# The taps of a 5x5 depthwise convolution: summed in a PSUM bank in 12 slots of a band instead of in an SBUF buffer in 19

**Profiler page.** The page is one execution under the profiler, slowest core; times in us unless marked ns, Lnnn a source line. Parts: engine busy times, 40 slices in busy tenths (PEclk is TensorE's granted clock), DMA queues, the critical chain, the costliest instruction groups (busy, mean ns, idle before and its releaser), DMA issues.

```text
span 13707.8 us, 498669 instructions
## 1 busy us (share of the span) xinstructions
PE 10759.4 (78%) x187900; PEld 8101.4 (59%) x187900; DVE 9356.9 (68%) x13829; ACT 8473.2 (62%) x17364; POOL 7025.2 (51%) x6167
## 2 busy tenths in 40 slices
PE   3678888888888888888888888888888888842888
PEld 2356666666666666666666666666666666631666
DVE  6558776776767677676767767676776767732854
ACT  1356666666666666666666666666666666631676
POOL 0035555545455554545555454555545454566467
PEclk8789999999999999999999999999999999976998
DMA  4244444445444444544444454444444444421444
GB/s 129 58 98 116 116 116 119 116 108 121 112 114 117 114 117 108 122 113 115 114 119 117 106 124 111 114 116 120 117 112 120 110 116 117 116 65 37 108 127 111
DMA packets 1847018, 1516.69 MB, mean 111 GB/s; under 512 B 1006688, under 2 KB 1381984, under 8 KB 1841568
## 3 DMA queue, kind: packets, MB, share of 16 engines
q1 hardware_dynamic: 1834468, 1474.31, 43.3%
q0 software_dynamic: 9216, 2.38, 0.2%
HBM read 1297.68 MB, written 178.25 MB: 108 GB/s over the span
## 4 chain that ended last, share of the span: by engine, by line
issue 33%; PE 21%; POOLq 18%; POOL 8%; DVEq 6%; DVE 5%; ACT 5%; SPq 2%; DMA 1%; ACTq 0%
POOLq L687 10%; POOLq L689 6%; PE windows L1024 4%; PE bank_small L982 4%; PE bank_small L1035 3%; DVEq L1509 3%; DVEq L1458 2%; POOL gbuf L758 2%; POOL wy L678 2%; PE windows L998 2%; PE bank_scores L901 1%; POOL val L691 1%; DVE ol L1510 1%; PE bank_post L955 1%; POOL prod L686 1%
## 5 line engine op out<-in xcount | busy, mean ns | idle before, releaser
L1571 DVE TENSOR_TENSOR prod<-windows,wy 128x640 f32<-128x640 f32 x4032 | 3294.9, 819 | 2345.9 <-PE windows L998 1642.4
L686 POOL TENSOR_TENSOR prod<-prod 128x768 f32<-128x768 f32 x1344 | 2459.8, 1830 | 3697.7 <-DVE prod L1571 3691.0
L1024 PE MATMUL windows<-fx,hats 64*64 64x80 f32 x129024 | 3317.1, 243 | 355.3 <-DVE valt L1560 123.4
L1024 PEld LDWEIGHTS windows<-fx,hats 64*64 64x64 f32 x129024 | 2662.2, 139 | 1578.2 <-issue 1492.8
L1233 ACT ACTIVATE hats<-hats,cst 128x512 f32<-128x512 f32 x4032 | 2867.5, 711 | 85.4 <-DMA hats<-sample_columns 51.7
L1510 DVE SCALAR_TENSOR_TENSOR ol<-xpad,lepw,ol 128x448 f32<-128x448 f32 x2688 | 2701.7, 1005 | 248.7 <-issue 17.2
L1237 ACT ACTIVATE hats<-hats 128x512 f32<-128x512 f32 x4032 | 2511.5, 623 | 21.3
L688 POOL TENSOR_TENSOR prod<-prod 128x384 f32<-128x384 f32 x1344 | 1588.5, 1182 | 198.0 <-issue 6.8
L982 PE MATMUL bank_small<-wom,ofp 128*128 128x216 f32 x8064 | 1642.6, 360 | 0.0
L1182 ACT ACTIVATE pr<-bank_scores,nmx 128x256 f32<-128x256 f32 x1568 | 656.4, 470 | 1509.4 <-DVE nmx L1488 1509.3
L691 POOL TENSOR_TENSOR val<-prod 128x384 f32<-128x384 f32 x1344 | 1407.4, 1047 | 270.1 <-issue 232.8
(11 more groups left out here) (193 smaller groups left out, 13176.2 us busy)
## 6 DMA issues: line engine op xcount, KB each, us to landing
hats<-sample_columns SPq DMA_DIRECT2D x2688, 336.0 KB
ksel<-k_windows SPq DMA_DIRECT2D x3136, 32.0 KB
vsel<-v_windows SPq DMA_DIRECT2D x3136, 32.0 KB
fx<-map_columns SPq DMA_DIRECT2D x64, 420.0 KB
xpad<-in_x SPq DMA_DIRECT2D x17, 1568.0 KB, 11.3
q_windows<-qb SPq DMA_DIRECT2D x112, 224.0 KB, 3.0
k_windows<-kb SPq DMA_DIRECT2D x112, 224.0 KB, 3.2
v_windows<-vb SPq DMA_DIRECT2D x112, 224.0 KB, 3.2
```

The lines of the kernel that those rows point to most:

```text
L686: pool.tensor_tensor(v[:, :, 0:n], v[:, :, 0:n], v[:, :, n:2 * n], ALU.add)
L1024: last[h] = pe.matmul(o[m], hat[:, m], fx[XP * h:XP * h + XP, g, row:row + WR, :].rearrange("p r c -> p (r c)"), start=True, stop=True)
L1571: dve.tensor_tensor(o, x, w.unsqueeze(3).to_broadcast([128, 2, CP * WR, CG]), ALU.mult).then_inc(s_wm, 1)
```

**Timings so far.**

- median of 3 runs: 13,684.42 us (13,674.05 to 13,690.25)
- the profiled execution's own time: 13,709.62 us
- its span: 13,707.8 us
- TensorE busy: 10,759.4 us (78%)
- VectorE busy: 9,356.9 us (68%)
- ScalarE busy: 8,473.2 us (62%)
- GpSimd busy: 7,025.2 us (51%)
- mean granted TensorE clock: 0.905 of full speed
- the 24 later taps of each band (L1510): 2,701.7 us in 2,688 instructions

**Computes.**

```python
kv_sel = jax.vmap(lambda t, i: t[i])(kv_pix, idx)          # 4 of 49 windows for each window
att = jax.nn.softmax(einsum(q_pix * SCALE, k_sel), axis=-1)
o = _unwin(einsum(att, v_sel))
v_img = kv[..., QK:].transpose(0, 3, 1, 2)
lepe = _dwconv(v_img, lepe_w, lepe_b).transpose(0, 2, 3, 1)   # 5x5, one filter per channel
o = (o + lepe) @ wo_w + wo_b
xh = xh + o
z = _ln(xh, ln2_g, ln2_b)
z = gelu(z @ mlp_w1 + mlp_b1) @ mlp_w2 + mlp_b2
xh = xh + z
```

**Modification.** The sum of the taps is kept in the first 448 columns of `bank_post` instead of in `ol`. So that the bank is free, the taps lie in the 12 slots between the last step of one band's post chain and the first of the next, with two or three in a slot. The add of the attention's output reads the bank and writes `ol`; the wait for the projection of the band before, which reads `ol`, moves from the first tap to this add.

```diff
+LSL = BSL - 9                      # BSL = 21
 def lepe_taps(n):
-    m = n - (P0 - BSL + 2)
-    if m < 0:
+    m = n - (P0 - LSL)
+    b, j = m // BSL, m % BSL
+    if m < 0 or b >= NB or j >= LSL:
         return None, ()
-    b, j = m // BSL, m % BSL
-    last = BSL - 2
-    if b >= NB or j >= last:
-        return None, ()
-    return b, range(25 * j // last, 25 * (j + 1) // last)
+    return b, range(25 * j // LSL, 25 * (j + 1) // LSL)
...
 def lepe(i, b, k):
-    olv = ol[:].rearrange("p (r c) -> p r c", c=W)
+    olv = bp[:, 0:BAND].rearrange("p (r c) -> p r c", c=W)
...
     if k == 0:
+        dve.drain()
         if b == 0:
             dve.wait_ge(s_vc, cnt(i, NB, NB))
-        else:
-            dve.wait_ge(s_po, cnt(i, 8 * NB, 8 * (b - 1) + 2))
...
 def post(i, b, k):
     if k == 0:
         dve.drain()
-        olr = rows_of(b)(ol[:])
-        dve.tensor_tensor(olr, olr, win(ob[b % 2][:]), ALU.add).then_inc(s_ol, 1)
+        if b:
+            dve.wait_ge(s_po, cnt(i, 8 * NB, 8 * (b - 1) + 2))
+        dve.tensor_tensor(rows_of(b)(ol[:]), rows_of(b)(bp[:, 0:BAND]), win(ob[b % 2][:]),
+                          ALU.add).then_inc(s_ol, 1)
```

**Effect.** The edit saved 1.5% of the run time.

The changed kernel takes 13,467.82 us (median of 4 runs, 13,454.7 to 13,485.3) against 13,680.56 us before, beside it: 213 us less, a ratio of 0.9845 with a 95% interval of 0.9828 to 0.9862. The profiled execution's span is 13,483.5 us, 224 us shorter than before.

A forecast was written before the change was run, and what follows sets the result against it. VectorE was taken to bound the dense slots, the post chain's hops the others. 1.5 us longer there against 4.5 us given back makes 3 us less a band, about 340 us over 112 bands: 13,350 us, 8 in 10 between 13,050 and 13,660.

The forecast's parts named there:

- A tap would take about 690 ns and VectorE lose 850 us: Taps on VectorE: 1,005 ns falls to about 690, as the residual add's 684; 0.31 us x 2,688 = 850 us less busy.
- The chain's slots would lose 9 us of VectorE's work for each band and give back half, 4.5 us: Post chain's nine slots: all taps leave, about 9 us less VectorE work; half counted, 4.5 us, since they await TensorE and ScalarE.
- The slots between the chains would hold 33 us of VectorE's work in place of 32 and take 1.5 us longer: A band's 12 other slots: all 25 taps there, 33 us of VectorE work for 32, plus nine 0.09 us gaps: 1.5 us longer.
- the balance: VectorE's work in the 12 slots: 32.1 - 16.4 + 25 x 0.69 = 33 us, with about 16 taps there before.
- 3 us a band, times 112: Whole run: 1.5 us longer in the 12 slots against 4.5 us given back, 3 us less a band, about 340 us less.
- The strongest way to the other side: Taps stay 0.95 us: dense slots grow some 7 us, chain returns 4, about 14,020 us; chance of slower by over 0.2%: 0.11.

**Why the prediction was right or wrong.**

The main cause, measured: the kernel is faster because a tap with its sum in PSUM no longer waits for GpSimd. With the taps in the same 12 slots, the sum in SBUF took 14,165 us and the sum in PSUM 13,468. Against the kernel before that ran beside each, the first is 473 us slower and the second 213 us faster, so the sum in PSUM is worth about 685 us there. The other half of the change, putting 25 taps into 12 slots in place of 19, costs: alone it is those 473 us, from 13,693 to 14,165. The gain of 213 us is what is left of the 685.

*A tap would take about 690 ns and VectorE lose 850 us.* Right: 689 ns and 851 us. The taps with two SBUF inputs ranged from 683 to 2,316 ns, and what stretches them is GpSimd. In the first round of the kernel before GpSimd does nothing between 480 and 740 us, and 138 taps take 94.45 us there, 684 ns each with both inputs in SBUF. Over the whole trace before, the 1,427 taps that overlap no GpSimd instruction took 683 to 689 ns, and the 1,261 that overlap one took 1,368 on average; in the changed kernel 1,492 taps overlap one, and they took 687 to 692. With the taps in the same 12 slots and under the same GpSimd add of 1.82 us, two taps took 3.31 us with the sum in SBUF and 1.45 us with it in PSUM. The kernel before shows the order in detail: GpSimd's add runs from 6,684.28 to 6,686.10, and the tap that starts at 6,684.63 ends at 6,686.59, half a microsecond after the add. The same holds for all 536 taps that began under this add: at the median they ended 0.48 us after it. (The first line is all engines from 480 to 740 us, GpSimd's 0.00 the last of the five; the second is the taps alone there.)

```profile
480.00:740.00 260.00, 168.96 (x1659) 100.86 (x1657) 163.28 (x283) 97.62 (x173) 0.00 (x0) 0.78 0.25 59
...
480.00:740.00 260.00, 94.45 (x138) 0.78 0.25 59
...
6684.28 1.82 POOL L686 TENSOR_TENSOR prod<-prod 128x768 f32<-128x768 f32 x1 [3.23 <-DVE prod L1571]
6684.63 1.96 DVE L1510 SCALAR_TENSOR_TENSOR ol<-xpad,lepw,ol 128x448 f32<-128x448 f32 x1
```

The Trainium skill states this in "SBUF — State Buffer", section "Who interferes with whom": "A DVE instruction with two SBUF inputs contends with a GpSimd instruction that reads SBUF", and one with at most one SBUF input, outside the two-port modes, does not. The trace agrees on both, with 2,316 ns at most for a tap of the first kind and 693 ns for one of the second.

*The chain's slots would lose 9 us of VectorE's work for each band and give back half, 4.5 us.* This is the step that failed. Nine taps did leave the chain's slots, but one of them was the first tap, of about 0.5 us, and two came after the residual add that ends the chain. So between the add that starts the chain and its end lay six later taps of 6.1 us, and VectorE's busy time there fell from 20.5 to 14.1 us. The chain gave back 1.4 us (31.5 to 30.1), less than a quarter of that. With no later taps in the whole program it took 31.5 us. VectorE's work had only filled idle time: its idle time in a chain rose from about 11 to 16 us. What does set the chain's length is not separated: TensorE is busy 25.6 of its 30.1 us, and the hops between TensorE and ScalarE take their time.

*The slots between the chains would hold 33 us of VectorE's work in place of 32 and take 1.5 us longer.* The place was right, the size and the sign were off: the stretch got 1.0 us shorter (41.3 to 40.3). That VectorE binds it shows when the taps alone are changed in the 12 slots: 35.0 us without the later taps, 40.3 with their sum in PSUM, 47.5 with it in SBUF. But the balance took 16 taps as those before where 18 lay between the chains, with the two after the residual add, and left out the add at the end of the taps, which the change shortened from 1.51 to 0.62 us. VectorE's busy time in the stretch fell from 37.6 to 35.4 us. The granted clock of TensorE was higher too, 0.961 in these stretches against 0.938 before, and 0.932 against 0.909 in the chains; what part of the 1.0 and the 1.4 us that is, no run separates.

*3 us a band, times 112.* That this came close is luck: the two errors nearly cancelled, and the chain and the stretch after it gave 1.4 + 1.0 = 2.4 us where 3 were forecast. Nor do all 112 bands count: only six of an image's seven have a chain beside the next band's taps, and the first round, which the forecast did not set apart, lost. It runs no deformable layer, so its taps never waited for GpSimd, and now they can't overlap with the chain. From the first add to the last residual add of that round the kernel before took 293.5 us and the changed one 322.6; the taps in 12 slots with the sum in SBUF took 314.1, so some 9 us of the loss came with the bank, and why stays open. The second image's first add comes 35 us later. Over the run: 15 rounds x 6 x 2.4 = 218 us less, 35 us more in the first round, and 45 us less in what is left of the other rounds (not traced to a cause), which makes 228 against 224 in the spans; the last two, again by luck, nearly cancel. The forecast was 13,350 us; the measured 13,468 lies in the range.

*The strongest way to the other side, that writing and rereading one PSUM bank makes a tap take 0.95 us,* did not happen: 687 to 693 ns, with 0.09 us of gap ahead of a tap before and after (248.7 and 231.4 us / 2,688). Only the first tap of a band, a `tensor_scalar`, got longer by writing the bank: 747 ns, where it took 504 at the median in SBUF.

**What to carry to other kernels.**

Look at the spread of a group and not only at its mean: a VectorE operation whose shortest is 683 ns and longest 2,316 is waiting for something inside its own time, and the same operation with an input in PSUM tells what it would cost without GpSimd. Then ask what the new buffer forces: here the bank belongs to the post chain, so the taps had to leave slots in which VectorE had idle time for slots in which it is the limit, and 473 of the 685 us gained were paid for that. What a move of work is worth is read from which engine is idle where it goes, not from how busy the slots are that it leaves.

**What the runs showed of the hardware.**

A VectorE operation with a single SBUF input was not free of GpSimd either: `tensor_scalar` from SBUF to SBUF took 514 ns at its median and up to 2,179, 822 on average. That was with the 24 later taps of a band in this form, their sum left out, in the old 19 slots. One that began 0.01 us after GpSimd's add of 1.83 us took 2.06 us:

```profile
6513.67 1.83 POOL L686 TENSOR_TENSOR prod<-prod 128x768 f32<-128x768 f32 x1 [4.52 <-DVE prod L1570]
6513.68 2.06 DVE L1510 TENSOR_SCALAR ol<-xpad,lepw,cols 128x448 f32<-128x448 f32 x1
```

In the first round, where GpSimd is idle, 138 of them took 70.81 us, 513 ns each. The same operation with its output in PSUM, the first tap of the changed kernel, took 746 to 749 ns: longer than 513, but it waited for nothing. The Trainium skill, in "SBUF — State Buffer", section "Who interferes with whom", counts `tensor_scalar` among the operations that can enter a mode with both ports and then contend; the waits here agree with it. That the taps of this form ran in such a mode, at 448 elements in 513 ns, no run here shows.

GpSimd lost less by the meeting than VectorE did: its busy time fell from 7,025 to 6,731 us with the change, 295 us, and VectorE's from 9,357 to 8,470, 887 us. Its longest add (L686 before, L687 after) took 1,830 ns on average before and 1,825 after, and the add of 384 elements behind it fell from 1,182 to 1,094. The order counts: before, 536 taps began under the longest add and took 1,952 ns on average, but only 13 of the 1,344 such adds began under a tap, and those 13 adds took 2,181 ns on average.
